# Keys and values of two token tiles from one latent transpose, each tile in its half of the array's rows, and pooling in two column groups

**Trace summary.** How to read it: one execution, slowest core, us unless ns; L and a number is a source line. 1 busy time by engine, 2 the same in 40 slices (tenths; PEclk the granted TensorE clock), 3 DMA queues, 4 the chain that set the end, 5 groups by cost and what they waited for, 6 DMA issues and landing times.

```text
span 536.6 us, 13968 instructions
## 1 busy us (share of the span) xinstructions
PE 459.7 (86%) x4085; PEld 326.3 (61%) x4085; DVE 367.2 (68%) x1217; ACT 295.5 (55%) x802; POOL 289.3 (54%) x446
## 2 busy tenths in 40 slices
PE   0677899999999999889999999999898714999991
PEld 0345566675666667466666666666654414999981
DVE  4345758887887888768888778887776341666661
ACT  1233556576565656646656656666554412777760
POOL 4265444564757465445657574564602330678884
PEclk9997999999999999989999999999998955999996
DMA  5014523415243351505142442515230522232320
GB/s 160 0 45 95 128 77 75 121 32 140 61 112 90 73 127 44 141 24 139 39 124 75 97 105 68 126 42 124 75 86 11 179 73 66 74 95 89 91 81 17
DMA packets 42104, 45.86 MB, mean 85 GB/s; under 512 B 8679, under 2 KB 35372, under 8 KB 41778
## 3 DMA queue, kind: packets, MB, share of 16 engines
q1 hardware_dynamic: 36636, 37.32, 27.7%
q0 software_dynamic: 2656, 6.31, 3.4%
q10 hardware_dynamic: 2748, 1.43, 1.0%
HBM read 29.29 MB, written 15.55 MB: 84 GB/s over the span
## 4 chain that ended last, share of the span: by engine, by line
PE 56%; DVE 11%; issue 9%; ACT 7%; POOL 6%; DMA 6%; SPq 2%; DVEq 1%; POOLq 0%; ACTq 0%
PE m L1144 16%; PE ps_max L1144 12%; PE ps_exp L1144 10%; PE ps_pv L1144 9%; DMA by_expert<-rows,slot_u 3%; POOL out L585 3%; ACT eqk L665 2%; DVE nmax L865 2%; ACT eqk L664 2%; DVE x1b L900 1%; PE m L1300 1%; POOL sum_out L457 1%; PE m L1191 1%; DMA tile_in<-by_expert 1%; PE m L1172 1%
## 5 line engine op out<-in xcount | busy, mean ns | idle before, releaser
L865 DVE TENSOR_REDUCE nmax<-ps_max 128x2 f32<-128x512 f32 (+1 forms) x192 | 130.8, 688 | 61.2 <-PE ps_max L1144 58.6
L652 ACT ACTIVATE prob<-ps_exp 128x512 f32<-128x512 f32 x192 | 114.9, 599 | 79.5 <-PE ps_exp L1144 78.1
L1144 PE MATMUL ps_max<-kst,qst 72*128 72x256 bf16 (+1 forms) x512 | 75.4, 249 | 3.2 <-DMA kst<-k_parts 2.3
L1144 PE MATMUL ps_exp<-qst,kst 75*128 75x128 bf16 (+1 forms) x512 | 74.4, 247 | 0.2
L1144 PE MATMUL ps_pv<-prob,vals 128*32 128x128 f32 (+1 forms) x1024 | 68.4, 340 | 0.0
L1144 PE MATMUL ps_max<-mask,ident 128*128 128x256 bf16 (+1 forms) x192 | 60.6, 315 | 0.0
L1144 PE MATMUL ps_exp<-mask,ident 128*128 128x256 bf16 (+1 forms) x192 | 59.8, 311 | 0.0
L457 POOL TENSOR_TENSOR kh<-eqk,sk 128x256 f32<-128x256 f32 x16 | 9.8, 612 | 92.3 <-DVE sk L855 92.3
L1144 PEld LDWEIGHTS ps_exp<-qst,kst 75*128 75x128 bf16 x512 | 44.9, 99 | 12.2 <-issue 1.2
L530 POOL DMA_INDIRECT by_expert<-rows,slot_u x32 | 33.6, 1050 | 34.2 <-DVE slot_u L949 26.8
L1144 PEld LDWEIGHTS ps_max<-kst,qst 72*128 72x128 bf16 x512 | 42.8, 102 | 10.4 <-issue 3.6
(11 more groups left out here) (177 smaller groups left out, 1063.5 us busy)
## 6 DMA issues: line engine op xcount, KB each, us to landing
qst<-q_parts SPq DMA_DIRECT2D x96, 96.0 KB
kst<-k_parts SPq DMA_DIRECT2D x96, 96.0 KB
tile_in<-by_expert SPq DMA_DIRECT2D x35, 128.5 KB, 2.1
q_parts<-part SPq DMA_DIRECT2D x16, 192.0 KB
k_parts<-part SPq DMA_DIRECT2D x16, 192.0 KB
x_in<-in_x SPq DMA_DIRECT2D x16, 128.0 KB, 2.2
q_parts<-part SPq DMA_DIRECT2D x16, 128.0 KB
prob<-in_w SPq DMA_DIRECT2D x2, 1024.0 KB, 4.8
```

The source lines that it names most:

```text
L652: act.activation(dst, src, ACT.Exp).then_inc(exp_ready, 1)
L865: dve.tensor_reduce(dst, src, axis=AX.X, op=ALU.max, negate=True).then_inc(max_read, 1)
L1144: return pe.matmul(o_, lhsT, rhs, start=start, stop=stop)
```

**Timings so far.**

- median of 3 runs: 537.98 us (537.49 to 540.71)
- the profiled execution's own time: 538.46 us
- its span in the profile: 536.6 us
- mean granted TensorE clock: 0.953
- TensorE busy: 459.7 us, 86% of the span
- VectorE busy: 367.2 us, 68%
- ScalarE busy: 295.5 us, 55%
- GpSimd busy: 289.3 us, 54%

**Reference program.**

```python
xn = layernorm(x)
# landmark attention
q = softmax(xn @ Wq + bq);  k = softmax(xn @ Wk + bk);  v = xn @ Wv + bv
k_landmarks = k.reshape(B, 64, 4, D).mean(axis=2)
mid = (k_landmarks @ k^T) @ (k * v)
out1 = (q @ k_landmarks^T) @ mid
# latent attention, 16 heads of 8, on rmsnorm(xn)
latent = layernorm(xr @ Wdkv.T, ln_g, ln_b)          # 64 features
k2 = rope(latent @ Wuk.T);  v2 = latent @ Wuv.T;  q2 = rope(xr @ Wq.T)
out2 = causal_softmax(q2 k2^T / sqrt(8)) @ v2 @ Wo.T
# then a top-1 mixture of 4 experts on rmsnorm(xn + out2), and all are added to x
```

**Change tried.** The normalised latent of both tiles is one 128x128 tile (2 x 64 features), transposed once; scale and bias are applied by the copy out of PSUM. The weights `wkv` stand twice, in rows 0 to 63 and 64 to 127, and each tile's keys and values come from one multiply over 64 rows, into a bank of its own. The pooling writes 32 landmarks per tile, each tile into its own column group, and the Gram product takes 64 rows. ScalarE copies keys and values per tile; the second softmax exponential of a sequence moves from the end of a step to behind the first exp chunk of the next step, and VectorE's reciprocal of the sums from ahead of the first maximum to behind the second one. A multiply for the bias ahead of the loop is dropped.

```diff
-        lat = two("lat", [P, T, P])
-        latT = two("latT", [L + 1, S])
+        lat = two("lat", [P, T, L])
+        latT = two("latT", [P, P])
...
             def rope_k(b, p):
-                pool.wait_ge(k_ready, b + 1)
+                pool.wait_ge(k_ready, 2 * b + 2)
...
-            def k_copy(b, p):
-                act.wait_ge(k_filled, b + 1)
+            def kv_copy(b, p, i):
+                act.wait_ge(kv_filled, 2 * b + 2)
                 act.wait_ge(krope_ready, past(2 * (b - 1)))
-                copy(kraw[p][:, :, :], m0[:, 0:S].rearrange("p (t n) -> p t n", t=T)).then_inc(k_ready, 1)
-
-            def v_copy(b, i):
-                act.wait_ge(v_filled, b + 1)
                 act.wait_ge(pv_filled, past(2 * (b - 3)))
-                for t in range(T):
-                    ins = copy(head_slots(vals[i][:, t, :, :], 0, HD),
-                               m1[:, t * D:(t + 1) * D].rearrange("p (j i d) -> p j i d", i=2, d=HD))
-                ins.then_inc(v_ready, 1)
+                for t, bank in ((1, m1), (0, m0)):
+                    copy(kraw[p][:, t, :], bank[:, 0:D]).then_inc(k_ready, 1)
+                    copy(head_slots(vals[i][:, t, :, :], 0, HD),
+                         bank[:, D:2 * D].rearrange("p (j i d) -> p j i d", i=2, d=HD)).then_inc(v_ready, 1)
+
+            def latT_copy(b, p):
+                act.wait_ge(latT_filled, b + 1)
+                act.activation(latT[p][:, :], m0[:, 0:P], ACT.Identity, scale=ln_g[:, 0:1], bias=ln_b[:, 0:1]).then_inc(latT_ready, 1)
...
                 if there(G):
-                    k_copy(G, g_)
-                    v_copy(G, (r + 1) % 4)
+                    kv_copy(G, g_, (r + 1) % 4)
                 early_exp(3)
+                if there(G):
+                    soft_exp(G, g_, 1)
...
                 if there(M):
                     exp_chunk(M, 0, 2)
-                if there(F_):
-                    soft_exp(F_, f, 1)
...
-                if there(G):
-                    soft_sum(G, g_)
                 reduce(0, 0)
                 if there(F_):
                     stats(x_in[(r + 2) % 4], bn[f], bn_ready, x_loaded[(r + 2) % 4], 4 * (F_ - (r + 2) % 4) + 16)
                     dve.wait_ge(bn_ready, 2 * F_ + 2)
                 reduce(0, 1)
+                if there(G):
+                    soft_sum(G, g_)
...
-                for t in range(T):
-                    ins = pe.transpose(m0[:, t * P:(t + 1) * P], lat[p][:, t, :], ident[:, :])
-                ins.then_inc(latT_filled, 1)
+                pe.transpose(m0[:, 0:P], lat[p][:, :, :].rearrange("p t l -> p (t l)"), ident[:, :]).then_inc(latT_filled, 1)
-            def k_(b, p):
+            def kv_(b, p):
                 pe.wait_ge(latT_ready, b + 1)
-                for t in range(T):
-                    ins = mm(m0[:, t * D:(t + 1) * D], latT[p][:, t * P:(t + 1) * P], wkv[:, 0:D])
-                ins.then_inc(k_filled, 1)
-
-            def v_(b, p):
                 pe.wait_ge(l0_ready, 2 * b)
-                for t in range(T):
-                    ins = mm(m1[:, t * D:(t + 1) * D], latT[p][:, t * P:(t + 1) * P], wkv[:, D:2 * D])
-                ins.then_inc(v_filled, 1)
+                for t, bank in ((1, m1), (0, m0)):
+                    rows_ = slice(t * L, (t + 1) * L)
+                    mm(bank[:, 0:2 * D], latT[p][rows_, :], wkv[rows_, :]).then_inc(kv_filled, 1)
             def qkT(b, p):
                 pe.wait_ge(qrope_ready, 2 * b + 2)
                 pe.wait_ge(krope_ready, 2 * b + 2)
+                pe.wait_ge(v_ready, 2 * b + 2)
...
                 for t in range(T):
-                    mm(m1[:, 0:D], pool4[:, t, :], kh[p][:, t, :], start=(t == 0), stop=(t == T - 1))
+                    landmarks = slice(t * L // T, (t + 1) * L // T)
+                    mm(m1[landmarks, 0:D], pool4[:, t, landmarks], kh[p][:, t, :])
...
-                mm(m1[:, 0:D], klC[p][:, 0:D], klC[p][:, 0:D]).then_inc(gram_filled, 1)
+                mm(m1[:, 0:D], klC[p][0:L, 0:D], klC[p][0:L, 0:D]).then_inc(gram_filled, 1)
```

More of the change, by code:

```diff
@@ L63, in build @@
         wb = sb("wb", [P, D + L])
-        wkv = sb("wkv", [L + 1, 2 * D])
-        ln_g = sb("ln_g", [L, 1])
-        ln_b = sb("ln_b", [L, L + 1])
+        wkv = sb("wkv", [P, 2 * D])
+        ln_g = sb("ln_g", [P, 1])
+        ln_b = sb("ln_b", [P, 1])
         n1w = sb("n1w", [P, 1])
@@ L207, in build @@
         moe_loaded = sem("moe_loaded")
-        bias_ready = sem("bias_ready")
         x_loaded = (sem("x_loaded0"), sem("x_loaded1"), sem("x_loaded2"), sem("x_loaded3"))
@@ L227, in build @@
         latT_ready = sem("latT_ready")
-        k_filled = sem("k_filled")
-        v_filled = sem("v_filled")
+        kv_filled = sem("kv_filled")
         pvs_ready = sem("pvs_ready")
@@ L291, in build @@
         bias_ready_v = sem("bias_ready_v")
-        lnb_filled = sem("lnb_filled")
         gate_filled = sem("gate_filled")
@@ L420, in _ @@
                 sp.dma_start(t[tuple(slice(None) for _ in t.shape)], dram[n]).then_inc(w_loaded, 16)
-            sp.dma_start(wkv[0:L, :], dram["wkv"]).then_inc(w_loaded, 16)
+            sp.dma_start(wkv[:, :], dram["wkv"]).then_inc(w_loaded, 16)
             load_x(1, 1)
@@ L726, in step @@
                 if there(F_):
-                    evac(F_, latT_filled, latT_ready, latT[f][:, :], m0[0:L + 1, 0:S])
+                    latT_copy(F_, f)
                 if there(M):
@@ L746, in _ @@
                 act.dma_start(t_[STACK:ROWS, :].bitcast(u32), dram["ones_k"]).then_inc(late_loaded, 16)
-            act.wait_ge(lnb_filled, 1)
-            copy(wkv[L:L + 1, :], m1[L:L + 1, 0:2 * D]).then_inc(bias_ready, 1)
+            act.wait_ge(w_loaded, 16 * NW)
             act.wait_ge(setup, 16)
@@ L842, in latent @@
                 for t in range(T):
-                    dve.tensor_scalar(lat[p][:, t, 0:L], qy[p][:, t, D:D + L], ymv[p][:, t, 0:1], yln[p][:, t:t + 1],
+                    dve.tensor_scalar(lat[p][:, t, :], qy[p][:, t, D:D + L], ymv[p][:, t, 0:1], yln[p][:, t:t + 1],
                                       ALU.subtract, ALU.mult).then_inc(lat_ready, 1)
@@ L1023, in step @@
                 reduce(1, 5)
-            for t_ in lat:
-                dve.memset(t_[:, :, L:P], 1.0)
             for t_ in mid:
@@ L1055, in _ @@
             normalise(0, 0, 0)
-            dve.wait_ge(bias_ready, 1)
-            dve.tensor_scalar(wkv[0:L, :], wkv[0:L, :], ln_g[:, 0:1], None, ALU.mult).then_inc(w_ready, 1)
             dve.wait_ge(late_loaded, 16 * NLATE)
@@ L1233, in pv @@
                     pe.wait_ge(exp_ready, 12 * b + 6 * g + 4)
-                    pe.wait_ge(v_ready, b + 1)
+                    pe.wait_ge(v_ready, 2 * b + 2)
                 if piece == 2:
@@ L1297, in mT_ @@
                 else:
-                    pe.wait_ge(v_ready, b + 3)
+                    pe.wait_ge(v_ready, 2 * (b + 2) + 1)
                 pe.wait_ge(msplit_ready, 4 * (2 * b + g + 1))
@@ L1303, in eqT_ @@
                 if isinstance(b, int) and b < 2:
-                    pe.wait_ge(v_ready, b + 1)
+                    pe.wait_ge(v_ready, 2 * b + 1)
                 else:
@@ L1344, in step @@
                 if there(G):
-                    k_(G, g_)
-                    v_(G, g_)
+                    kv_(G, g_)
                 if there(O):
@@ L1434, in _ @@
             pe.wait_ge(w_loaded, 16 * NW)
-            mm(m1[0:L + 1, 0:2 * D], ln_b[:, :], wkv[0:L, :]).then_inc(lnb_filled, 1)
-            pe.wait_ge(w_ready, 3)
+            pe.wait_ge(w_ready, 2)
             pe.wait_ge(mid_ones, 2)
@@ L1514 @@
     rows = lambda a, n: np.broadcast_to(a.reshape(1, -1), (n, a.size))
-    lnb = np.zeros((L, L + 1), np.float32)
-    lnb[:, L] = g["ffn_ln_b"]
     a = constants()
@@ L1521 @@
         "wb": np.concatenate([g["ffn_Wq"].T[:, by_dim], g["ffn_Wdkv"].T], 1),
-        "wkv": np.concatenate([g["ffn_Wuk"].T[:, by_dim], g["ffn_Wuv"].T], 1),
+        "wkv": np.concatenate(2 * [np.concatenate([g["ffn_Wuk"].T[:, by_dim], g["ffn_Wuv"].T], 1)]),
         "n1w": g["ffn_norm1_w"][:, None], "n2w": g["ffn_norm2_w"][:, None],
-        "ln_g": g["ffn_ln_g"][:, None], "ln_b": lnb,
+        "ln_g": np.tile(g["ffn_ln_g"], 2)[:, None], "ln_b": np.tile(g["ffn_ln_b"], 2)[:, None],
         "wo": g["ffn_Wo"].T, "gate": g["ffn_gate_w"].T, "gate_b": rows(g["ffn_gate_b"], P),
```

**Forecast.** TensorE was taken as nearly gapless at 23.57 us per sequence, with a new wait for GpSimd's krot; +1.5 us before the transposes less about 0.35 behind gives +1.15 us times 16, or +18 us: 556 us, range 545 to 564.

**Effect.** Slower: a run takes 6.4% more time than it did.

The changed kernel takes 573.27 us (median of 4 runs, 570.68 to 576.28), against 538.42 us for the kernel before in the same comparison: a ratio of 1.064, 95% interval 1.059 to 1.069. It is slower by about 35 us. The profiled execution took 570.68 us, its span is 568.9 us, the mean granted TensorE clock 0.948. TensorE is busy 82% of the span instead of 86%, with 466.2 us of busy time instead of 459.7.

A forecast was written before the change was run, and what follows sets the result against it.

The forecast's parts named there:

- the new wait: TensorE ahead of the q and k transposes, waiting for krot: some 2.4 us in every sequence.
- its side: Whole kernel: slower by over 1%, chance 0.83; within 1% 0.08; faster by over 1% 0.09.
- the +1.15 us: Net loss per sequence, from one key multiply to the next: +1.5 us up to the transposes, about 0.35 given back behind.
- the filling of the pipeline: First sequences: no term of their own; the same +1.15 us was taken for all 16 sequences.
- The way from the key multiply to the transposes: TensorE, key multiply to q and k transposes: grows by 1.8 - 0.27 = 1.5 us, whatever the multiplies before it save.
- The give-back behind the transposes: TensorE behind the q and k transposes: pooling and the latent transpose give back about 0.35 us per sequence.
- the savings of the packing: TensorE per sequence: latent transpose about 0.1 us, up to half of 1.05 us of key/value multiplies, about 0.25 of pooling.
- slack of 0.27 us: Before the change, krot ended at 283.65 and TensorE reached the q and k transposes at 283.92, 0.27 us to spare.

**Why the kernel became slower, and where the prediction was right and wrong.**

**The main cause** is the new place of the second softmax exponential on ScalarE and of the reciprocal of the softmax sums on VectorE. With this order alone, without any of the packing, the kernel before went from 538.2 to 574.2 us; with the whole change it takes 573.3 us; with the old order put back into the changed kernel it takes 544.6 us. The path is GpSimd: its stream does `soft_k`, which needs the reciprocal, ahead of `rope_k`, which needs only the keys, and TensorE transposes the result of `rope_k`. With these two swapped on GpSimd and the late order kept, the kernel takes 542.6 us. Which of the two moves does it was not run by itself. In the steady step of the changed kernel the exponential ends at 281.58 us and the second maximum at 282.67, so the reciprocal stands there behind the maximum; by this trace the late exponential alone would have held it until at least 3.16 us after the multiply (an estimate), where it ended at 2.25 us before.

**Right: the new wait and its side.** The prediction said that the reciprocal would come some 1.8 us later, that GpSimd was waiting for just this, and that TensorE would stand in front of the transposes of q and k. The reciprocal came 2.07 us later against the multiply, `krot` as much later behind it, and TensorE waits there 28.8 us in all. The side was right by this mechanism, not by luck.

**Wrong: the size, +18 us forecast and +35 us measured, above the range.** The prediction added +1.5 us ahead of the transposes and -0.35 us behind them, and took the +1.15 us 16 times. Both terms were wrong, and so was counting the filling of the pipeline like a steady step. In the profiled executions the span grew by 32.3 us where the sum had 18.4: the twelve steps from the fourth sequence to the last lost 1.87 us each instead of 1.15 (8.7 us more in all), the filling 7.2 us more, and the end of the program was 2.0 us shorter.

- *The way from the key multiply to the transposes was put at +1.5 us and is +1.90 us* (8.23 against 6.33). I took the second maximum's end over from the trace of before and moved it a little earlier. But VectorE has hardly a gap from the pair of maxima at the start of the multiply to this point, so what TensorE finished sooner did not pull VectorE along: that pair starts 0.19 us ahead of the multiply (278.23) instead of 0.46 (277.13), and the reciprocal's end was put 4.06 us after the start of the multiply and was 4.32 us after it. Another 0.11 us is the step from krot to the transposes, which I had counted as nothing. Nor did TensorE come to the wait earlier, as forecast: it was put there 5.5 us after the multiply, for a wait of 2.4 us, but on its way it waits twice for VectorE (0.27 and 0.17 us), and it is there after 6.55 us, for a wait of 1.68.
- *The give-back behind the transposes was put at 0.35 us and is 0.07 us.* The pooling did get shorter: from its first multiply to the next product 0.31 us instead of 0.55. But the Gram product over 64 rows holds its place for 0.41 us instead of 0.22, and the products around both start later. From the multiply of values ahead of the pooling to the chunk behind the Gram product it is 3.01 us, against 2.96 before: nothing was gained. One latent transpose less gave 0.10 us. The Trainium skill, TensorEngine Tiling (Array Packing), section Tiling Modes, says that changing the tiling mode drains TensorE. The trace agrees in that the Gram product, 64 rows between whole-array matmuls, takes 0.19 us more than over 128 rows; that a drain is the reason is not shown, as no run put the 128 rows back alone. The lines before, and after:

```profile
262.05 0.42 PE L1144 MATMUL ps_pv<-prob,vals 128*32 128x128 f32 x8
262.40 0.71 PE L1144 MATMUL m<-kh,pool 128*128 128x128 f32 x4
262.95 0.61 PE L1144 MATMUL m<-k,kh 128*128 128x128 f32 x4
...
264.79 0.39 PE L1144 MATMUL m<-klC 128*128 128x128 f32 x2
265.01 0.38 PE L1144 MATMUL ps_max<-kst,qst 72*128 72x256 bf16 x2
```

```profile
288.31 0.42 PE L1137 MATMUL ps_pv<-prob,vals 128*32 128x128 f32 x8
288.56 0.39 PE L1137 MATMUL m<-kh,pool 128*32 128x128 f32 x4
288.87 0.71 PE L1137 MATMUL m<-k,kh 128*128 128x128 f32 x4
...
290.91 0.48 PE L1137 MATMUL m<-klC 64*128 64x128 f32 x2
291.32 0.39 PE L1137 MATMUL ps_max<-kst,qst 72*128 72x256 bf16 x2
```

- *The filling of the pipeline was counted like any step.* By the fourth sequence 11.8 us are lost, where four steps of 1.15 us make 4.6. There is little other work beside the chains there, and TensorE's waits in front of the first four qrot transposes are 10.5 us in all, against 3.4 before (the second alone 3.85 us): that is 7.1 of the 11.8. The rest was not separated by a run. Part of it is the clock: in the second sequence two projections took 1.65 us each (at 39.96 and 42.62 us), where they took 0.91 us before. The order alone, without the packing, loses 10.2 us by the fourth sequence, the packing alone 7.7 us; the two do not add up.

**Where the savings of the packing went.** In the steady part TensorE does less, and the step is no shorter: with the old order put back it is 23.72 us against 23.57. The key and value multiplies take 0.67 us to the next instruction instead of 0.89; with two halves fully side by side it would have been about half. But on the way from there to the transposes TensorE, busy for 86% of the span, now waits 0.29 us for the copies of the values and 0.20 us for VectorE, which has hardly a gap there. I took TensorE's row without gaps as a proof that it was the limit; in this stretch it was about as long as VectorE's. This is read from the traces: no run took work from VectorE there.

**The remaining 6 us of the packing** lie in the first sequences. With the old order put back, the trace has TensorE at the lower clock (1.2 GHz) up to about 61 us, and for 7 us more behind that, where the kernel before was at the upper one (2.4 GHz) from about 36 us, but for 7 us: the same four matmuls of a projection took 1.49 us in the one and 0.81 us in the other. When 20 useless transposes kept TensorE at work where it waits in the first two steps, the kernel came down by 4.2 us, to 540.4 us, and the fourth qrot transposes started 5.0 us earlier in its trace. That fits the lower clock as the reason, but why it stays low for so long is open. Two other kernels with the packing and without useless transposes, one with `rope_k` ahead of `soft_k` and one with an early dummy copy on ScalarE, first have the upper clock by 41 and 40 us in their traces, and their fourth qrot transposes start 4.0 and 5.3 us earlier. There is one trace of each kernel, and the clock of the other executions in this stretch is not known.

A smaller part may be a load of ScalarE's tables of 1.28 us. The old kernel had it run while waiting for other things, at 10.30 us, since an early copy for the bias called for it. The change dropped this copy, and the load moved to 15.88 us, in front of the first copy that TensorE waits for. With an early dummy copy, on the kernel with the old order, the first latent transpose came 1.3 us earlier and the kernel took 542.1 us; its interval overlaps that without the copy, so the load's share of the time is not settled. What makes the end of the program 2.0 us shorter is not known.

**What to carry to other kernels.**

When an instruction moves later in one engine's stream, follow its result through the streams that take it: an engine that works in order passes the delay on to everything that stands behind the taker, needed or not, and slack of 0.27 us does not hold 2 us. Before counting on a busy engine's savings, look whether another engine has no gap in the same stretch, for then little may come of them. The filling of a pipeline is to be counted by itself: the chains are bare there, and TensorE's clock came up at anything from about 36 to 61 us in the traces of this kernel's variants without added work.

**What the runs showed of the hardware.**

Work that nothing reads can make a kernel faster: ten transposes in each of two places where TensorE waits took a kernel from 544.6 to 540.4 us. In its trace a projection behind them took 0.81 us instead of 1.49. The clock is the likely reason, but two kernels without such work had it up by 41 us too.

Two tiles of 64 rows did not run in half the time: four matmul instructions of 64x256 float32 in the two halves of the rows took 0.67 us to the next instruction, eight of 65x128 over the whole array 0.89, both at the upper clock.

Some small VectorE operations were seen to last until the GpSimd operation beside them ended. In the changed kernel this one takes 0.65 us, 0.17 us in the kernel before, where no GpSimd operation runs beside it:

```profile
284.98 0.65 DVE L821 TENSOR_SCALAR lnv<-lnv 128x2 f32<-128x2 f32 x1
```

It ends at 285.63, and so does, within 0.03 us, GpSimd's

```profile
284.88 0.72 POOL L455 TENSOR_TENSOR rb<-kraw,rope_s 128x256 f32<-128x256 f32 x1
```

The Trainium skill, SBUF — State Buffer, section SBUF: two separate sides, has the two engines share a pair of ports that one of them holds for a whole instruction; the trace agrees with 0.65 us against 0.17. It does not befall every operation: a reciprocal of two columns at 284.37 us took its usual 0.17 us beside GpSimd's `ra`. Here it is off the main cause, as the reciprocal of the sums was late by the order. But with `rope_k` ahead of `soft_k` on GpSimd such an operation of 0.58 us instead of 0.17 stood on the path, and TensorE waited 0.56 us for it.
